# Edge counts with a destination window per ten runs, and one more one-hot row made by VectorE

**Profile.** The page is one execution under the profiler, slowest core; times in us unless marked ns, Lnnn a source line. Parts: engine busy times, 40 slices in busy tenths (PEclk is TensorE's granted clock), DMA queues, the critical chain, the costliest instruction groups (busy, mean ns, idle before and its releaser), DMA issues.

```text
span 1331.9 us, 19378 instructions
## 1 busy us (share of the span) xinstructions
PE 1255.2 (94%) x6567; PEld 828.1 (62%) x6568; DVE 557.6 (42%) x1512; ACT 462.4 (35%) x991; POOL 198.8 (15%) x201
## 2 busy tenths in 40 slices
PE   4899999999999989989999999999989999989797
PEld 2554467466546645548877887877655587664465
DVE  8999833111124335110000000001187345677894
ACT  5799643222112220001111111111113343338893
POOL 2000000000000004711111111111173000013480
PEclk8999999999999989989999999999998999999899
DMA  9200000000020020175134611662563000200011
GB/s 206 95 1 1 1 2 1 0 1 1 0 95 21 30 108 1 20 259 207 47 118 164 233 50 46 229 231 83 205 188 117 1 33 1 72 0 0 1 30 49
DMA packets 42949, 98.25 MB, mean 74 GB/s; under 512 B 4113, under 2 KB 6603, under 8 KB 41845
## 3 DMA queue, kind: packets, MB, share of 16 engines
q1 hardware_dynamic: 28613, 68.70, 15.5%
q0 software_dynamic: 6144, 16.45, 4.5%
q10 hardware_dynamic: 8112, 12.08, 2.5%
HBM read 81.02 MB, written 16.17 MB: 73 GB/s over the span
## 4 chain that ended last, share of the span: by engine, by line
PE 73%; DVE 13%; POOL 4%; issue 4%; ACT 2%; DMA 2%; ACTq 1%; DVEq 1%; POOLq 0%
PE psum L450 34%; PE psum L1864 14%; PE psum L1908 7%; PE psum L1840 4%; PE psum L2070 4%; POOL slot_tokens L711 3%; PE psum L478 1%; PE psum L1936 1%; PE psum L1887 1%; DVE sb_hT_conv L1455 1%; ACT sb_htok L834 1%; DVE sb_stats L458 1%; DVE sb_x_res L1269 1%; PE psum L1981 1%; POOL sb_blk L655 1%
## 5 line engine op out<-in xcount | busy, mean ns | idle before, releaser
L450 PEld LDWEIGHTS psum<-sb_blk,sb_w_reg 128*128 128x128 f32 x1792 | 204.0, 192 | 12.7 <-issue 12.7
L450 PE MATMUL psum<-sb_blk,sb_w_reg 128*128 128x128 f32 x1792 | 205.2, 275 | 1.6 <-issue 1.6
L1864 PE MATMUL psum<-sb_z_reg_r,sb_hT_conv_r 125*125 125x512 f32 x400 | 169.0, 423 | 0.6 <-DVE sb_z_last L1109 0.4
L450 PE MATMUL psum<-sb_w_reg,sb_hT_conv 128*125 128x512 f32 (+1 forms) x376 | 167.2, 594 | 0.0
L1239 DVE TENSOR_TENSOR sb_blk<-sb_blk,psum 128x256 f32<-128x256 f32 x56 | 23.6, 421 | 276.9 <-ACT sb_blk L805 276.9
L1864 PE MATMUL psum<-sb_htok_r,sb_hT_conv_r 125*125 125x512 f32 x300 | 118.8, 396 | 0.0
L450 PEld LDWEIGHTS psum<-sb_w_reg,sb_hT_conv 128*125 128x125 f32 (+1 forms) x376 | 68.3, 187 | 76.6 <-issue 75.9
L450 PE MATMUL psum<-sb_hT_conv,sb_w_reg 128*128 128x416 f32 (+3 forms) x336 | 101.8, 459 | 0.8 <-ACT sb_hT_conv L484 0.8
L1908 PE MATMUL psum<-sb_w_reg,sb_blk 128*128 128x512 f32 x224 | 100.8, 592 | 0.0
L784 ACT CAST sb_hT_conv_r<-sb_a_reg 125x625 fp32r<-125x625 f32 x80 | 56.2, 716 | 115.5 <-PE psum L1864 115.5
L1864 PEld LDWEIGHTS psum<-sb_z_reg_r,sb_hT_conv_r 125*125 125x125 f32 x400 | 74.7, 187 | 23.0 <-issue 5.4
(11 more groups left out here) (396 smaller groups left out, 1753.0 us busy)
## 6 DMA issues: line engine op xcount, KB each, us to landing
sb_hT_conv<-w_expert SPq DMA_DIRECT2D x7, 2048.0 KB, 9.9
sb_w_reg<-w_expert SPq DMA_DIRECT2D x6, 2048.0 KB, 18.2
sb_hT_conv<-w_expert SPq DMA_DIRECT2D x7, 1024.0 KB, 12.4
slot_outs<-sb_blk ACTq DMA_DIRECT2D x28, 256.0 KB
sb_w_reg<-w_expert SPq DMA_DIRECT2D x6, 1024.0 KB, 20.0
sb_w_reg<-w_gnn SPq DMA_DIRECT2D x1, 4096.0 KB, 44.4
sb_w_reg<-w_qkv SPq DMA_DIRECT2D x1, 3072.0 KB, 21.3
slot_outs<-sb_blk ACTq DMA_DIRECT2D x1, 2560.0 KB, 10.6
```

The source lines that it names most:

```text
L450: ins = e.matmul(out, l, r, start=(n == 0), stop=(n == len(pairs) - 1))
L1864: ins = e.matmul(psum[0:TP, b, :], counts_at(l, 2 * i + n // NT)[:, s % HALF_T, :], z[s], start=(n == 0), stop=(n == len(pairs) - 1))
```

**Old kernel.**

| | before |
|---|---|
| median of 3 runs | 1332.99 us |
| profiled execution, span | 1331.9 us |
| TensorE (PE) busy | 1255.2 us (94%) |
| VectorE (DVE) busy | 557.6 us (42%) |
| ScalarE (ACT) busy | 462.4 us (35%) |
| 80 to 110 us, the middle of the loop over runs | PE 29.45, DVE 30.00, ACT 28.94 us busy of 30 |
| 25 to 35 us, granted clock of TensorE | 0.50 |
| 40 to 157 us, granted clock of TensorE | 1.00 |

**Computes.**

```python
x = x + gnn(_layernorm(x), ...)       # 3 layers, this is where the change acts
x = x + ffn_moe(_layernorm(x), ...)
x = x + gnn_attention(_layernorm(x), ...)
x = x + ffn_patterns(_layernorm(x), ...)

# gnn, 1250 nodes, 512 features, 40000 edges sorted by dst
# dst = floor(1250 * u ** 2), u uniform in 0 to 1
deg = segment_sum(ones_like(dst), dst)
for l in range(3):
    neigh = segment_sum(h[src], dst) / clip(deg, 1.0)
    h = h @ Ws_self[l] + neigh @ Ws_neigh[l] + bs[l]     # relu but for the last
```

**Modification.** Each class of ten runs has its own window width. The key of an edge is built with that width, and `hot_key`, the product and the window are cut to it. For runs below number 60 ScalarE makes two rows of `hot_lo` and VectorE two. The layer norm's and layer 0's steps within the loop begin one iteration later; layer 0's products are spread at 8 for 7 runs, so that all 76 lie in the loop (69 did), and all ten splits of z on VectorE lie in it (8 did).

```diff
+CLASS = 10
+CLASS_WIN = (8, 12, 18, 22, 28, 32, 36, WIN)
+WIDE_LO = 36
+def run_win(t):
+    return CLASS_WIN[t // CLASS]
+def lo_by_act(t):
+    return 3 if run_win(t) >= WIDE_LO else 2
...
-        FIRST_LN, FIRST_Z = 4, 10
+        FIRST_LN, FIRST_Z, Z_GAP = 5, 11, 7
...
# ScalarE, in the loop
-                    for j in range(3):
+                    for j in range(lo_by_act(t)):
...
-                    e.activation(hot_lo[r % 2][:, 0:3, :], sq_lo[r % 2], ACT.Relu, bias=1.0,
+                    e.activation(hot_lo[r % 2][:, 0:k, :], sq_lo[r % 2][:, 0:k, :], ACT.Relu, bias=1.0,
...
# VectorE, ahead of the loop
+            e.wait_ge(edge_pool, WIN_ROW)
+            e.tensor_scalar(last_base, win_row, -1.0, float(N_TOK), ALU.mult, ALU.add).then_inc(v_own, v.up())
+            e.tensor_tensor(by_run(key), by_run(tile_i), win_row.unsqueeze(2).to_broadcast([TP, RUNS, RUN]),
+                            ALU.mult).then_inc(v_own, v.up())
+            e.wait_ge(v_own, v.n)
+            e.tensor_tensor(key, key, dst_f, ALU.add).then_inc(v_own, v.up())
...
# VectorE, in the loop
-                    c = RUN * t + 3
-                    e.tensor_scalar(hot_lo[n][:, 3, :], neg_iota, neg_lo[:, c:c + 1], None, ALU.is_equal)
+                    for j in range(lo_by_act(t), RUN):
+                        c = RUN * t + j
+                        e.tensor_scalar(hot_lo[n][:, j, :], neg_iota, neg_lo[:, c:c + 1], None, ALU.is_equal)
                     for j in range(RUN):
                         c = RUN * t + j
-                        e.tensor_scalar(hot_key[n][:, j, :], key_iota, key[:, c:c + 1], None,
+                        e.tensor_scalar(hot_key[n][:, j, 0:NT * w], key_iota[:, 0:NT * w], key[:, c:c + 1], None,
                                         ALU.is_equal).then_inc(hot_ready, 1)
...
-                    window = adj[:, :, bass.ds(at, WIN)]
-                    e.tensor_tensor(window, window, psum[0:TP, r % 3, 0:KEYS].rearrange("p (s n) -> p s n", s=NT),
+                    window = adj[:, :, bass.ds(at, w)]
+                    e.tensor_tensor(window, window, psum[0:TP, r % 3, 0:NT * w].rearrange("p (s n) -> p s n", s=NT),
                                     ALU.add).then_inc(adj_added, 1)
...
-                for i in every(t, FIRST_Z + 7, 8):
+                for i in every(t, FIRST_Z + 6, Z_GAP):
                     vec_z(e, 0, i, z_bank(0, i), z_lo_rows)
...
-            for i in range(NT - 2, NT):
-                vec_z(e, 0, i, z_bank(0, i), z_lo_rows)
...
# TensorE
+        def products_to(t):
+            return min(max(0, (t - FIRST_Z) * 8 // Z_GAP), 8 * NT - KD)
...
-                    ins = e.matmul(psum[0:TP, t % 3, 0:KEYS], hot_lo[n][:, j, :], hot_key[n][:, j, :],
-                                   start=(j == 0), stop=(j == RUN - 1))
+                    ins = e.matmul(psum[0:TP, t % 3, 0:NT * run_win(t)], hot_lo[n][:, j, :],
+                                   hot_key[n][:, j, 0:NT * run_win(t)], start=(j == 0), stop=(j == RUN - 1))
                 ins.then_inc(adj_mm, 1)
-                pe_first_product(e, t - FIRST_Z)
+                for product in range(products_to(t), products_to(t + 1)):
+                    pe_first_product(e, product)
 
-            for n in range(STATIC_RUNS - FIRST_Z, 8 * NT - KD):
+            for n in range(products_to(STATIC_RUNS), 8 * NT - KD):
                 pe_first_product(e, n)
```

More of the change, by code:

```diff
@@ L31 @@
 KEYS = NT * WIN
-PASSES = -(-N_TOK // WIN)
 FAR = 4096.0
@@ L38, with squares_to @@
 STATIC_RUNS = RUNS - 1
-STEPS = 104
+CLASS = 10
+CLASS_WIN = (8, 12, 18, 22, 28, 32, 36, WIN)
+PASSES = 1 + -(-(N_TOK - min(CLASS_WIN)) // WIN)
+WIDE_LO = 36
+STEPS = 92
+def run_win(t):
+    return CLASS_WIN[t // CLASS]
+def lo_by_act(t):
+    return 3 if run_win(t) >= WIDE_LO else 2
+def squares_to(t):
+    return sum(lo_by_act(r) for r in range(t))
+ALL_SQUARES = squares_to(STATIC_RUNS)
 N_GNN = 3
@@ L179, in build @@
                    for n in range(2)]
-        first_dst, base = (w_conv_flat[0:TP, 1600 + n * RUNS:1600 + (n + 1) * RUNS] for n in range(2))
+        first_dst, base, past_win, last_base = (
+            w_conv_flat[0:TP, 1600 + n * RUNS:1600 + (n + 1) * RUNS] for n in range(4))
         reach_spread = htok_flat[0:RUNS, 1536:1536 + 2 * RUNS]
@@ L185, in build @@
         win_junk = htok_flat[0:TP, 1960:1960 + PASSES - 1]
+        win_row = htok_flat[0:TP, 2048:2048 + RUNS]
         TAIL = D - KD * TP
@@ L368, in build @@
             sem(n) for n in ("edge_pool", "edge_vec", "dst_turned", "runs_spread"))
-        IDENT, IOTAS, WIN_IOTA, TURNS, A_ZERO = 2, 4, 5, 7, 8
+        IDENT, IOTAS, WIN_IOTA, TURNS = 2, 4, 5, 7
+        WIN_ROW = TURNS + len(CLASS_WIN)
+        A_ZERO = WIN_ROW + 1
         CONSTS, DST_F, NEG_LO, KEY0, REACH, KEY = 5, 6, 7, 8, 11, 13
@@ L687, in gpsimd @@
                    allow_small_or_imprecise_dtypes=True).then_inc(edge_pool, 1)
-            e.iota(win_iota, [[WIN, PASSES - 1]], base=WIN, channel_multiplier=0,
+            e.iota(win_iota, [[WIN, PASSES - 1]], base=0, channel_multiplier=0,
                    allow_small_or_imprecise_dtypes=True).then_inc(edge_pool, 1)
@@ L692, in gpsimd @@
             e.memset(turn_i[:, 0:1], STATIC_RUNS).then_inc(edge_pool, 1)
+            for n, w in enumerate(CLASS_WIN):
+                e.memset(win_row[:, n * CLASS:(n + 1) * CLASS], float(w)).then_inc(edge_pool, 1)
             e.memset(a_reg[:, A_ROW * NT // 2:], 0.0).then_inc(edge_pool, 1)
@@ L900, in scalar @@
                     r = t - 1
-                    e.wait_ge(lo_squared, 3 * (r + 1))
+                    k = lo_by_act(r)
+                    e.wait_ge(lo_squared, squares_to(r + 1))
                     if r >= 2:
                         e.wait_ge(adj_mm, r - 1)
-                    e.activation(hot_lo[r % 2][:, 0:3, :], sq_lo[r % 2], ACT.Relu, bias=1.0,
+                    e.activation(hot_lo[r % 2][:, 0:k, :], sq_lo[r % 2][:, 0:k, :], ACT.Relu, bias=1.0,
                                  scale=-1.0).then_inc(lo_ready, 1)
@@ L910, in scalar @@
                     act_turned(e, i, 6 + i % 2)
-                for i in every(t, FIRST_Z + 6, 8):
+                for i in every(t, FIRST_Z + 5, Z_GAP):
                     act_z_hi(e, 0, i, z_bank(0, i))
-                for i in every(t, FIRST_Z + 10, 8):
+                for i in every(t, FIRST_Z + 9, Z_GAP):
                     if i < NT - 1:
@@ L918, in scalar @@
             for n in range(HALF_T):
-                e.wait_ge(lo_squared, 3 * STATIC_RUNS + n)
+                e.wait_ge(lo_squared, ALL_SQUARES + n)
                 e.activation(above[0], adj[:, HALF_T + n, 0:N_TOK], ACT.Relu, bias=minus_exact[0:TP],
                              accum_out=lo_sum[:, HALF_T + n:HALF_T + n + 1]).then_inc(lo_squared, 1)
-            e.wait_ge(lo_squared, 3 * STATIC_RUNS + HALF_T)
+            e.wait_ge(lo_squared, ALL_SQUARES + HALF_T)
             act_counts(e, 0, 0)
@@ L1388, in vec_keys @@
         def vec_keys(e):
-            e.tensor_scalar(base, first_dst, float(N_TOK - WIN), None, ALU.min).then_inc(v_own, v.up())
-            e.tensor_tensor(by_run(gap), by_run(dst_f), first_dst.unsqueeze(2).to_broadcast([TP, RUNS, RUN]),
+            e.tensor_tensor(base, first_dst, last_base, ALU.min).then_inc(v_own, v.up())
+            e.tensor_tensor(past_win, first_dst, win_row, ALU.add).then_inc(v_own, v.up())
+            e.wait_ge(v_own, v.n)
+            e.tensor_tensor(by_run(gap), by_run(dst_f), past_win.unsqueeze(2).to_broadcast([TP, RUNS, RUN]),
+                            ALU.subtract).then_inc(v_own, v.up())
+            e.tensor_tensor(by_run(key), by_run(key), base.unsqueeze(2).to_broadcast([TP, RUNS, RUN]),
                             ALU.subtract).then_inc(v_own, v.up())
             e.wait_ge(v_own, v.n)
-            e.tensor_tensor(by_run(key), by_run(key0), base.unsqueeze(2).to_broadcast([TP, RUNS, RUN]),
-                            ALU.subtract).then_inc(v_own, v.up())
-            e.tensor_scalar(gap, gap, float(WIN), FAR, ALU.is_ge, ALU.mult).then_inc(v_own, v.up())
+            e.tensor_scalar(gap, gap, 0.0, FAR, ALU.is_ge, ALU.mult).then_inc(v_own, v.up())
             e.wait_ge(v_own, v.n)
@@ L1432, in vector @@
             e.tensor_tensor(run_span, psum[0:TP, 1, RUNS:2 * RUNS], first_dst, ALU.subtract).then_inc(v_own, v.up())
+            e.wait_ge(v_own, v.n)
+            e.tensor_tensor(run_span, run_span, win_row, ALU.subtract).then_inc(v_own, v.up())
             e.wait_ge(v_own, v.n)
@@ L1441, in vector @@
             e.tensor_scalar(more_i, widest[:, 1:2], 1.0, None, ALU.add).then_inc(edge_vec, 1)
-            e.memset(win_at[:, 2:3], 0.0).then_inc(edge_vec, 1)
+            e.memset(win_at[:, 2:3], -float(WIN)).then_inc(edge_vec, 1)
             e.wait_ge(edge_vec, KEY)
@@ L1447, in vector @@
                 if t < STATIC_RUNS:
-                    n = t % 2
+                    n, w = t % 2, run_win(t)
                     if t >= 2:
```

(18 more changed lines are left out.)

**Predicted.** VectorE, never idle, was taken to bound the loop, TensorE nearly as full. After the weights' landing the larger engine times sum to about 108.5 us, ending near 147 instead of 157; 10 us off gives 1323 us, 1319 to 1328.5 (8 in 10).

**After the run.** Run time stayed within half a per cent, down by 0.33%.

| | before | after |
|---|---|---|
| median of 12 runs | 1333.68 us | 1328.94 us |
| range of the runs | 1331.05 to 1338.83 | 1326.07 to 1334.2 |
| ratio to before, 95% interval | | 0.9967 [0.9953, 0.9981] |
| profiled execution, span | 1331.9 us | 1325.0 us |
| VectorE busy | 557.6 us | 543.5 us |

The account below looks back on a forecast made before the run.

Parts of the forecast that it names:

- The windows' gain on VectorE: Loop over fixed runs: a window of w columns saves VectorE (40 - w) x 21 ns a run, less 0.16 us in the first sixty.
- The first runs' gain is lost at the weights' landing: Early loop: the first layer-0 product waits for its weights until 38.56 us, so time counts only from there.
- The last fixed run ends near 147 instead of 157: Loop's end: after the weights' landing, the larger engine time plus VectorE's layer norms and splits sums to about 108.5 us.
- Taking the seven layer-0 products from behind the loop: Behind the loop: removing these 6 us of products brings nothing itself, as VectorE, not TensorE, was waited for.
- Four edge products: TensorE in the loop: estimated at no less than 0.4 us a run, the weight loads limiting them.
- The extra one-hot row: VectorE in the first sixty fixed runs: a second one-hot row gives back 0.16 us a run.
- The way to the other side: TensorE longer at half clock, stalled rings and one-hot rows dearer than 0.16 end at about 1336 us; slower 0.05.
- stalls by the iterations with two products: Loop: TensorE's two-product iterations stall the two-deep rings; part of the strongest way to the other side, no size of its own.

**Why the prediction missed.**

Forecast was 1323 us, 1319 to 1328.5; measured were 1328.94.

- *The windows' gain on VectorE is (40 - w) x 21 ns a run, less 0.16 for the extra one-hot row.* Right. At a window of 28 an iteration takes 1.49 us where these terms give 1.48, and two one-hot rows take 0.32. With the windows widened again, and nothing else undone but the row that goes with them, the kernel took 1340.69 us and the counts were complete 14.06 us later.
- *The first runs' gain is lost at the weights' landing.* Right. The first layer-0 product began at 38.80 us where it had begun at 38.56, and TensorE's idle time ahead of it grew from 1.58 to 5.62 us.
- *The last fixed run ends near 147 instead of 157.* Missed by about 3 us: that run's four products on TensorE ended at 150.1 instead of 157.0, and the counts were complete 7.86 us earlier, not 10. The sum took every layer-0 product at 0.86 us, but the first two took 1.86 and 1.82. TensorE was at half rate there from 28 us at the latest: four turns of the layer norm took 0.86 us, and 0.43 at 46 us. With idle products ahead of the wait for the weights, the first layer-0 product took 0.96 us, the stretch from it to the complete counts shrank from 118.65 to 116.22 us (126.75 before the change), and the kernel took 1324.63 us. With wide windows TensorE was at full rate there without them, so it is the thin work of the narrow windows that leaves it at half rate.
- *Taking the seven layer-0 products from behind the loop brings nothing and costs nothing, as the last run waits there for VectorE.* This step failed, and it is the main miss. The wait was read rightly; but the products had kept TensorE at work in it. Without them TensorE idled 4.78 us, the granted clock fell from 1.00 to 0.50, and the 30 degree products took 8.42 us instead of 5.64. With five idle products in their place the degree products took 5.64 us and the kernel 1325.73 us. With real products back behind the loop (eight), and one a run within it, the layers' products began 3.56 us earlier, counted from the first layer-0 product, and the kernel took 1325.42 us. The Trainium skill, "TensorE: Matmul & The Clock Gate", section "What's actually happening", has it that the throttled state is the default and that activity releases it. By that rule idle time on TensorE is no free time, and this trace agrees: the granted clock was 1.00 while TensorE was at work, fell within its idle stretch, and came back to 1.00 between 162 and 164 us, in the middle of the degree products.
- *Four edge products take TensorE no less than 0.4 us.* Too much: at 120 columns and full rate four took 0.23 us (44.97 to 45.20). It changed nothing where VectorE sets the pace.
- *The extra one-hot row costs VectorE 0.16 us.* Right; what it bought was small. With ScalarE making three rows throughout, the bound moved to ScalarE (busy 9.67 of 10 us), the counts were complete 1.6 us later, counted from the first layer-0 product, and the time was the same, 1328.76 us.
- *The way to the other side: TensorE, idle ahead of the weights, is longer at half clock.* It happened, and was priced as a rare case of its own instead of as a term of the sum. Its size was about 2.4 us, far from turning the result. Of its other part, stalls by the iterations with two products, little is seen: one product a run made the loop 2.67 us shorter, and about 2.4 of that (0.12 us in each of the last 20 runs) stood in the sum already.

The cause of the measured outcome: narrow windows take work from VectorE, which bounds the loop, 14.06 us up to the complete counts (with the moved row). The denser layer-0 products and the longer setup cost 6.20 us there when windows are wide. That leaves 7.86 us, and 2.86 of it went to a low clock behind the loop. The two terms that the forecast lacked, 2.4 us for the half-rate start and 2.8 for the degree products, account for the distance between the 10 us forecast and the 4.74 measured. With both stretches of low rate filled the kernel took 1323.65 us, ratio 0.9915 [0.9896, 0.9935], 10.5 us under the kernel before on the same chip. So VectorE's terms were right, and the clock was missing in the sum. Packing the products into the loop did not pay: against one product a run and eight behind the loop it lost 3.56 us, 2.78 of it by the clock.

**What to carry to other kernels.**

Work that fills an engine's wait isn't free to move only because it is off the chain of waits: on TensorE it may be what keeps the clock up for the products behind the wait. Where a change leaves TensorE less to do ahead of a wait that ends at a fixed time, as that for weights from memory, look in the trace for the rate of its products there, count the first ones behind the wait at that rate, or fill the wait with products that nobody reads. Here two products were 1.9 us longer for it. A good place for real filler work is the one where TensorE would wait in any case: here one product a run and eight behind the loop did as well as the idle ones.

**What the runs showed of the hardware.**

The granted clock of the profile missed one stretch of half rate. In the changed kernel it lasted from 28 us at the latest, where four turns of the layer norm took 0.86 us against 0.43 later, to about 43: the first layer-0 product took 1.86 us where the third took 0.91. And yet the windows there read 1.00 (busy time of each engine, the clock, then memory traffic):

```profile
34.00:38.00 4.00, 0.00 (x0) 0.00 (x0) 3.00 (x15) 2.80 (x9) 0.00 (x0) 1.00 1.01 426
38.00:39.00 1.00, 0.20 (x1) 0.20 (x2) 0.00 (x0) 0.00 (x0) 0.00 (x0) 1.00 0.53 211
...
40.00:41.00 1.00, 1.00 (x6) 0.38 (x5) 0.00 (x0) 0.00 (x0) 0.00 (x0) 1.00 0.30 131
```

The kernel before, in the same part of the work, reads 0.50 from 24 to 37 us and its first product takes 0.96. The distance between the starts of equal products told the rate in both. The Trainium skill, "TensorE: Matmul & The Clock Gate", section "Seeing it yourself", warns that trace events of the clock gate have been seen to be unreliable; this trace agrees, with 1.00 read where products took 1.86 us instead of 0.91.

The idle products cost nothing that the traces show, but there was little room for more. The three ahead of the weights took 3.82 us in one run, with 2.10 us of waiting left, and 4.46 in the other, where layer 0's first product followed at 37.46 with no waiting left.
